# Marking the first records of equal keys: by TensorE products behind the heads of the second attention, not by VectorE in the output projection

## The chip, the core and the metric

The kernel runs on one core of one Trainium2 chip. The metric is the device time of one execution in microseconds (us). The engines are named as the profile names them: PE (TensorE; PEld is its weight load), DVE (VectorE), ACT (ScalarE), POOL (GpSimd) and SP (SyncE, which here only issues DMAs). Each engine works through its own instructions in the order of the program and waits at semaphores.

## What is computed

A graph network with 1250 nodes of 768 features and 20000 edges, in four layers; each adds its input to the layer's output and normalizes the rows. The first layer has three graph attentions and an output projection, the second is a graph convolution, the third an attention of twelve heads, the fourth sums transformed messages by relation and target node:

```python
# layer 1, at its end: three attention outputs side by side, one product
node_emb = jnp.concatenate(xs, axis=1)
return jax.nn.relu(node_emb @ W_out + b_out)
...
# layer 3: attention of 12 heads with 64 features each
w = jnp.exp(e - m[dst])
denom = jax.ops.segment_sum(w, dst, num_segments=n)
alpha = w / jnp.maximum(denom[dst], 1e-16)
msg = alpha[:, :, None] * ft[src]
...
# layer 4: mean over the edges of one relation and one target
seg = edge_type * n + dst
agg = jax.ops.segment_sum(x[src], seg, num_segments=N_REL * n)
cnt = jax.ops.segment_sum(ones, seg, num_segments=N_REL * n)
mean = agg.reshape(N_REL, n, -1) / jnp.maximum(cnt, 1.0).reshape(N_REL, n, 1)
h1 = jnp.einsum('rni,rio->no', mean, W_rel) + x @ W_root + b_rgcn
```

For layer 4 the edges lie sorted by relation in 190 tiles of 128 records. A record has three numbers: source, key (target and relation) and the target row of its message. Records of one tile with the same key are summed by a product before they are stored, so only the first of them may add to its target row. All later ones get a dummy row instead. Finding the records that have an equal key ahead of them in their tile, and writing the dummy row into them, is the step that the change moves.

## The kernel before, in words

All 1250 nodes lie in ten row tiles of 128 (`NT`), features in six chunks of 128 (`KC`), records in 190 tiles (`RT`), these in 48 batches of four (`KB`, `KEY_BATCHES`). The stages follow one another; all five engines `meet` between the large ones.

**Output projection** (`sp_wout`, `act_wout`, `dve_wout`, `pool_wout`, class `Dense`). The weight has three parts, l = 0, 1, 2, one for each attention output. For each part, ten row tiles are multiplied. For tile j, SP reads the rows (L224), PE turns them (six transposes, L265), ACT adds the bias and makes a rounded copy (L386, L393), DVE subtracts to get the low part (`low_rows`, L410), and PE multiplies (36 matmuls, `products`, L302), which waits for `low_rows` of its tile. DVE then adds the product to the sum (L1545). PE turns tile j+2 behind the product of tile j. Late in parts 0 and 1 (j from 6) DVE also splits the next part's weight chunks (L401, L402); SP loads that weight in six pieces between the row tiles (L218), and in part 2 it waits, between the first and the second row tile, until all three weights are split, then reads four pieces of the next layer's weight (L1497).

**Marking in the output projection.** POOL (`pool_same`) reads four tiles' keys, spread over all partitions, compares them with each tile's own keys (four L1397, one 128x128 compare each), multiplies with the strict triangle `tri` (L1400) and tells DVE. DVE (`dve_target`) takes the maximum of each row (L1409), tells POOL that it may go on, and sets the target row to the larger of itself and the mark times the dummy row (L1411). `TARGETS` places these calls in DVE's program: behind `low_rows` of tile j+2, three batches for each tile j < 6 and two for the others, in parts 0 and 1 (not at part 0, tile 0). POOL's one buffer `same0` holds one batch, so POOL and DVE take turns.

**Second attention** (`att2`, layer 3; class `Attention` with `narrow`). Twelve heads with ten units each. For one unit ACT writes three relu pieces to PSUM (L1297), PE adds a shift row to each (L1216), ACT takes the exponent (L1306), DVE multiplies with the counts (`weigh`, L1156), PE sums over the unit (three matmuls, L1243). Two units ahead DVE runs `maximum` (L1128). At a head's end ACT copies the sums out (L1316); PE turns them back behind unit 1 of the next head (`turn_back`, ten small transposes, L1227); DVE divides (L1167 to L1170). POOL has nothing to do in this stage.

Behind it come the norm of layer 3 (`dve_root`: L1870, L1871, ...), the root product, and 190 record tiles (`pe_rel`, L2070), the longest stage.

Of the kernel before, what the change touches and what calls it, by code (L numbers as in the profile page):

```python
# [77 lines left out]
def build(nc, a, out):  # L78
    ctx = ExitStack()
    with ctx:  # L80
# [401 lines left out]
        padrel3 = padrel.rearrange("p (k c) -> p k c", c=REC)  # L482
        dummy_row = small[:, 60:61]
        s_edges = sem("edges_in")
# [267 lines left out]
        def pool_phase1(g, step):  # L752
# [19 lines left out]
            step(g.iota(small[:, 61:62].bitcast(I32), [[0, 1]], base=NP, channel_multiplier=1))  # L772
            step(g.tensor_copy(dummy_row, small[:, 61:62].bitcast(I32)))
            step(g.memset(relrec[:, REC * RT:], 0))
            g.wait_ge(s_pads, 32)
# [208 lines left out]
        class Attention:  # L984
# [216 lines left out]
            def pe(self, pe):  # L1201
# [145 lines left out]
        key_rows = drec[:, 0:KB * P].bitcast(U16).rearrange("p (u n) -> p u n", u=2)  # L1347
        s_keys, s_keyt, s_keyst = (sem(n) for n in ("keys_ready", "keys_turned", "key_rows_stored"))
        s_keyin = [sem(f"key_rows_in{u}") for u in range(2)]
# [19 lines left out]

        same0 = xplain[:, 4 * D:4 * D + KB * P // 2].bitcast(BF16).rearrange("p (k n) -> p k n", n=P)  # L1370
        s_keyin0 = [sem(f"key_rows_in_first{u}") for u in range(2)]

        KEY_BATCHES = (RT + KB - 1) // KB
        s_same0, s_later = sem("equal_keys_marked"), sem("later_keys_found")

        def batch(b):
            return KB * b, min(KB * (b + 1), RT)

        def pool_same(g, step):

            def load(b):
                g.dma_start(key_rows[:, b % 2, :], key_batch(b)).then_inc(s_keyin0[b % 2], 16)

            step(g.tensor_copy(keys, rel3[:, :, 1]))
            g.wait_ge(s_keyst, 32)
            load(0)
            for b in range(KEY_BATCHES):
                k0, k1 = batch(b)  # L1390
                if b:
                    g.wait_ge(s_later, b)
                if k1 < RT:
                    load(b + 1)
                g.wait_ge(s_keyin0[b % 2], 16 * (b // 2 + 1))
                for w in range(k1 - k0):
                    step.count(g.tensor_scalar(same0[:, w, :], key_rows[:, b % 2, w * P:(w + 1) * P], keys[:, k0 + w:k0 + w + 1], None, ALU.is_equal))  # L1397
                step.wait()
                found = same0[:, 0:k1 - k0, :]
                g.tensor_tensor(found, found, tri[:, :].unsqueeze(1).to_broadcast([P, k1 - k0, P]), ALU.mult).then_inc(s_same0, 1)  # L1400

        def dve_target(v, step, b):

            k0, k1 = batch(b)
            later, target = small[:, 48:48 + k1 - k0], rel3[:, k0:k1, 2]
# [5 lines left out]
        TARGETS = {(l, j): 3 if j < 6 else 2 for l in range(2) for j in range(NT) if l or j}  # L1413
        TARGET_OF, at = {}, 0
        for place, count in TARGETS.items():
            TARGET_OF[place] = range(at, min(at + count, KEY_BATCHES))
            at += count
        assert at >= KEY_BATCHES

# [92 lines left out]
        def dve_wout(v, step):  # L1512
# [6 lines left out]
            for l in range(3):  # L1519
# [13 lines left out]
                for j in range(NT):  # L1533
# [31 lines left out]
        def pool_wout(g, step):  # L1565

            pool_same(g, step)
            g.wait_ge(s_split4, 3 * KC)
# [425 lines left out]
        def pool_rel(g, step):  # L1994
# [218 lines left out]
        def _(v):  # L2213
# [25 lines left out]
        def _(g):  # L2239
# [39 lines left out]
```

## Time and profile before

| | |
|---|---|
| median of 3 runs | 3975.81 us (3974.92 to 3977.04) |
| the profiled execution: its own time | 3976.65 us |
| its span, first to last instruction | 3975.1 us |
| PE busy | 3529.9 us (89%) |
| DVE busy | 1988.5 us (50%) |
| ACT busy | 1683.7 us (42%) |
| POOL busy | 2105.7 us (53%) |
| mean granted TensorE clock | 0.951 of full speed |

The stages around the change, by their first instructions: the output projection from 1111 us to about 1530 us, the second attention's heads from about 1790 us to 2220 us, the record tiles from about 2320 us.

A row of a timeline reads: start, duration, engine, line, operation, output<-inputs, shapes, how many were merged; in brackets the idle time of that engine just before and who ended it. A row of the stretches gives busy time (and number of instructions) of each engine, then the granted clock (1.00 is 2.4 GHz, 0.50 is 1.2 GHz), the DMA share and GB/s. A row of the waits: engine, line, what it waited for; us in total, times, longest. A row by line: duration in ns as min/median/max, then first and last start.

### The profile page before, as it was taken

What the parts mean: (1) busy time and instruction counts of PE and PEld (TensorE: products, weight loads), DVE (VectorE), ACT (ScalarE), POOL (GpSimd) and SP (SyncE); (2) the same over time, 40 slices, a digit from 0 to 9 for tenths busy, and PEclk for the clock granted to TensorE, in tenths of its full rate; (3) what the DMA queues carried; (4) which work ended last, traced back from release to release, by engine and by line L of the source; (5) the groups of instructions that cost most, each with busy time, mean ns of one, the idle gap of its engine ahead of it and who ended that gap; (6) DMA issues with size and microseconds to landing.
All of it is one profiled execution on the core that took longest, in us unless ns stands there. A gap on an engine that the chain in (4) does not pass through costs nothing.

```text
span 3975.1 us, 58893 instructions
## 1 busy us (share of the span) xinstructions
PE 3529.9 (89%) x18834; PEld 2986.5 (75%) x18835; DVE 1988.5 (50%) x2792; ACT 1683.7 (42%) x2913; POOL 2105.7 (53%) x1655
## 2 busy tenths in 40 slices
PE   7998867999964669956999899999999999999998
PEld 3555427999964668952333489999999999999988
DVE  8245788888533254469998542332323323321034
ACT  1113687888821122126999323333333333333221
POOL 7887874666647740000000057777777777777500
PEclk9999998999986779987999999999999999999999
DMA  5343202232242232132110367767667676675421
GB/s 184 80 112 91 54 8 74 75 92 75 77 122 54 57 94 70 56 104 71 40 40 27 130 186 178 177 155 180 167 169 179 155 180 175 159 180 107 86 96 66
DMA packets 175521, 435.20 MB, mean 109 GB/s; under 512 B 39950, under 2 KB 62501, under 8 KB 175398
## 3 DMA queue, kind: packets, MB, share of 16 engines
q0 software_dynamic: 69184, 193.10, 22.7%
q1 hardware_dynamic: 91878, 214.54, 16.8%
q10 hardware_dynamic: 14336, 26.07, 1.9%
q8 instruction: 59, 0.97, 0.1%
q14 instruction: 64, 0.52, 0.0%
HBM read 301.01 MB, written 132.24 MB: 109 GB/s over the span
## 4 chain that ended last, share of the span: by engine, by line
PE 43%; ACT 7%; DVE 2%; issue 2%; DMA 1%; POOL 0%; SPq 0%; ACTq 0%; DVEq 0%; POOLq 0%
PE ps L2070 30%; PE ps L2057 6%; ACT work L1306 3%; ACT ps L1297 3%; PE ps L1667 3%; PE ps L310 2%; PE ps L302 2%; DVE work L1128 1%; PE ps L1243 1%; DVE work L1156 0%; ACT work L1316 0%; DMA ct<-x_d 0%; PE ps L328 0%; DVE work L1170 0%; PE ps L1216 0%
## 5 line engine op out<-in xcount | busy, mean ns | idle before, releaser
L2070 PE MATMUL ps<-wsplit,xsplit 128*128 x6840 | 1234.8, 337 | 0.0
L2070 PEld LDWEIGHTS ps<-wsplit,xsplit 128*128 128x128 f32 x6840 | 1180.2, 188 | 0.0
L2110 ACT ACTIVATE ct<-ps,invs 128x768 f32<-128x768 f32 x190 | 171.3, 902 | 917.2 <-PE ps L2070 917.2
L1964 DVE CAST wsplit<-wplain 128x768 fp32r<-128x768 f32 x210 | 125.4, 597 | 854.7 <-PE ps L2070 837.6
L1306 ACT ACTIVATE work<-ps,work 128x418 f32<-128x418 f32 x720 | 438.8, 632 | 109.6 <-PE ps L1216 104.1
L302 PE MATMUL ps<-wsplit,xsplit 128*128 128x384 f32 x1800 | 364.0, 364 | 120.9 <-DVE xsplit L410 120.6
L1253 PE MATMUL ps<-hbuf,work 128*128 128x193 f32 x2400 | 455.4, 328 | 15.2 <-DVE work L1170 13.1
L2003 POOL TENSOR_TENSOR xsplit<-ct,xsplit 128x768 fp32r<-128x768 f32 x190 | 449.0, 2363 | 0.2
L302 PEld LDWEIGHTS ps<-wsplit,xsplit 128*128 128x128 f32 x1800 | 349.7, 210 | 125.6 <-DVE xsplit L410 85.8
L1253 PEld LDWEIGHTS ps<-hbuf,work 128*128 128x128 f32 x2400 | 408.3, 190 | 42.5 <-issue 16.8
L1297 ACT ACTIVATE ps<-work,lr 128x418 f32<-128x418 f32 x720 | 431.6, 634 | 5.9 <-DMA work<-lrow_d 5.9
L1156 DVE SCALAR_TENSOR_TENSOR work<-work,cnt 128x1250 f32<-128x1250 f32 x240 | 349.6, 1457 | 135.0 <-ACT work L1306 134.2
L1998 POOL DMA_INDIRECT ct<-x_d,relrec x190 | 208.0, 1095 | 326.8 <-PE ps L2057 322.9
L2020 POOL DMA_INDIRECT acc_d<-ct,relrec x190 | 342.8, 1804 | 59.0 <-issue 32.5
L1243 PE MATMUL ps<-work,hbuf 128*65 128x512 f32 x720 | 326.6, 536 | 35.7 <-DVE work L1156 31.9
L1423 POOL DMA_INDIRECT invs<-inv_d,relrec x190 | 304.9, 1605 | 67.0 <-issue 57.6
L1908 POOL DMA_DIRECT2D x_d<-work x10 | 5.4, 542 | 567.4 <-DVEq L1873 567.4
L1965 DVE TENSOR_TENSOR wsplit<-wplain,wsplit 128x768 fp32r<-128x768 f32 x210 | 291.2, 1387 | 7.3
L1216 PE MATMUL ps<-work 128*128 128x418 bf16 x720 | 248.5, 346 | 31.2 <-DMA work<-shift_d 26.8
L793 POOL DMA_INDIRECT dstrec_d<-work x160 | 221.3, 1383 | 63.8 <-issue 63.8
L793 POOL DMA_INDIRECT relrec_d<-work x160 | 225.9, 1412 | 48.8 <-issue 48.8
L1216 PEld LDWEIGHTS ps<-work 128*128 128x128 bf16 x720 | 70.2, 98 | 197.0 <-ACT ps L1297 143.4
(230 smaller groups left out, 4767.6 us busy)
## 6 DMA issues: line engine op xcount, KB each, us to landing
wplain<-in_L_gnn_W_rel SPq DMA_DIRECT2D x34, 2304.0 KB, 12.3
work<-lrow_d SPq DMA_DIRECT2D x47, 625.0 KB, 3.8
feat_d<-work ACTq DMA_DIRECT2D x30, 386.0 KB, 3.5
hbuf<-feat_d SPq DMA_DIRECT2D x60, 193.0 KB, 2.5
gat_d<-work POOLq DMA_DIRECT2D x12, 960.0 KB, 5.3
xplain<-gat_d SPq DMA_DIRECT2D x30, 384.0 KB
work<-xa_d SPq DMA_DIRECT2D x27, 384.0 KB
wplain<-x_d SPq DMA_DIRECT2D x20, 384.0 KB, 3.1
```

Of the source, the lines that this page charges most:

```text
L302: last = pe.matmul(ps[:, 4 + 2 * u + h, 0:HALF], x[:, u, c * P:(c + 1) * P], w[:, c * D + h * HALF:c * D + (h + 1) * HALF], start=(q == 0 ...
L793: g.indirect_dma_start(out=(relrec_d, dstrec_d)[which], out_offset=bass.IndirectOffsetOnAxis(addr[:, which, t:t + 1], 0), in_=(relpay[:, t ...
L1156: v.scalar_tensor_tensor(p[:, 0:N], p[:, 0:N], 1.0, cnt3[:, q % NT, 0:N], ALU.min, ALU.mult).then_inc(self.s_p, 1)
L1216: pe.matmul(ps[:, b, 0:c1 - c0], self.ones128, self.crow[h % 2][:, c0:c1], start=False, stop=True, skip_group_check=True).then_inc(self.s_ ...
L1243: last = pe.matmul(ps[0:C + 1, 3 + k, 0:n1 - n0], self.feat(h, s), p[:, n0:n1], start=(s == 0), stop=(s == NT - 1))
L1253: last = pe.matmul(ps[:, self.b0 + b, t * (C + 1):(t + 1) * (C + 1)], p[:, dt * P:(dt + 1) * P], self.feat(h, s), start=(s == 0 and t == 0 ...
L1297: act.activation(ps[:, b, 0:c1 - c0], self.Rb[h % 2][:, c0:c1], ACT.Relu, bias=lr[:, col:col + 1]).then_inc(self.s_relu, 1)
L1306: act.activation(self.p[q % 3][:, c0:c1], ps[:, b, 0:c1 - c0], ACT.Exp, bias=self.l2[:, col:col + 1], scale=1.0 - SLOPE)\
L1423: g.indirect_dma_start(out=invs[:, k:k + 1], out_offset=None, in_=inv_d, in_offset=bass.IndirectOffsetOnAxis(relrec[:, REC * k + 1:REC * k ...
L2003: g.tensor_tensor(xlo7[:, k % XW, :], xt7[:, k % 2].rearrange("p c n -> p (c n)"), xhi7[:, k % XW, :].bitcast(F32), ALU.subtract).then_inc ...
L2020: g.indirect_dma_start(out=acc_d[k % 2], out_offset=bass.IndirectOffsetOnAxis(relrec[:, REC * k + 2:REC * k + 3], 0), in_=msg7[:, k % 2, : ...
L2070: last = pe.matmul(ps[:, 4 + 2 * (u % 2) + h, 0:HALF], x[:, u, c * P:(c + 1) * P], w7[:, bass.ds(base + (lo * KC * D + c * D + h * HALF), ...
```

## The change

- POOL no longer marks in the output projection, and DVE no longer takes maxima or sets target rows there (`pool_same`, `dve_target`, `TARGETS` go).
- `pool_marks` runs when POOL enters the second attention. It works in ten groups (`MARK_HEADS`) of 20 tiles (`MARKS`): it copies 20 key columns, then compares five batches, four tiles each, with the keys read by its own DMAs, two batches ahead. No product with `tri`. Before each later group it waits until PE has used up the one before (`s_counted`).
- `pe_first` is put into `turn_back` of heads 0 to 9, behind that function's waits and ahead of its ten transposes: it waits for the group's marks and makes 20 products of a 128x128 mark tile (bf16) with one column of powers of two, into free PSUM columns of the banks used for turning back.
- `dve_targets` runs once, between the second attention and the norm of layer 3: two `tensor_scalar` over some 100 PSUM columns each (times the inverse power, at least 2.5: there is an equal key ahead), and one `scalar_tensor_tensor` over 190 target rows.
- SP waits for the ten groups ahead of the first rows of layer 3's norm, and POOL's first message store waits for the target rows. POOL makes the powers of two in the first phase (two `iota`, one copy).

```diff
@@ pool_phase1
+            step(g.iota(small[:, 56:57].bitcast(I32), [[0, 1]], base=190 * ONE, channel_multiplier=-ONE))
+            step(g.iota(doubling.bitcast(I32), [[0, 1]], base=64 * ONE, channel_multiplier=ONE))
+            step(g.tensor_copy(halving, small[:, 56:57]))
@@ turn_back
                     if h:
                         pe.wait_ge(self.s_free, self.at["free"] + self.banks * h)
+                    if h < MARK_HEADS:
+                        pe_first(pe, h)
                     for dt in range(NT):
@@
-        def pool_same(g, step):
...
-                for w in range(k1 - k0):
-                    step.count(g.tensor_scalar(same0[:, w, :], key_rows[:, b % 2, w * P:(w + 1) * P], keys[:, k0 + w:k0 + w + 1], None, ALU.is_equal))
-                step.wait()
-                found = same0[:, 0:k1 - k0, :]
-                g.tensor_tensor(found, found, tri[:, :].unsqueeze(1).to_broadcast([P, k1 - k0, P]), ALU.mult).then_inc(s_same0, 1)
-        def dve_target(v, step, b):
...
-            v.wait_ge(s_same0, b + 1)
-            step(v.tensor_reduce(later, same0[:, 0:k1 - k0, :], AX, ALU.max))
-            v.sem_inc(s_later, 1)
-            step(v.scalar_tensor_tensor(target, later, dummy_row, target, ALU.mult, ALU.max))
+        def pool_marks(g, step):
...
+            for h in range(MARK_HEADS):
+                if h:
+                    g.wait_ge(s_counted, h)
+                n = marked(h)
+                step(g.tensor_copy(head_keys[:, 0:n], rel3[:, MARKS * h:MARKS * h + n, 1]))
+                for k in range(0, n, KB):
+                    b = (MARKS * h + k) // KB
+                    g.wait_ge(s_keyin0[b % 2], 16 * (b // 2 + 1))
+                    for at in range(k, k + KB):
+                        w = at - k
+                        step.count(g.tensor_scalar(same0[:, at, :], key_rows[:, b % 2, w * P:(w + 1) * P], head_keys[:, at:at + 1], None, ALU.is_equal))
+                    step.wait()
+                    if b + 2 < KEY_BATCHES:
+                        load(b + 2)
+                g.sem_inc(s_marks, 1)
+        def pe_first(pe, h):
+            pe.wait_ge(s_marks, h + 1)
+            sums = first_sums(h)
+            for at in range(marked(h)):
+                last = pe.matmul(sums[:, at:at + 1], same0[:, at, :], halving, start=True, stop=True)
+            last.then_inc(s_counted, 1)
+        def dve_targets(v, step):
+            v.wait_ge(s_counted, MARK_HEADS)
...
+                step.count(v.tensor_scalar(later[:, half * b:half * b + n], ps[:, 6 + b, FIRST_SUM:FIRST_SUM + n], doubling, 2.5, ALU.mult, ALU.is_ge))
...
+            step(v.scalar_tensor_tensor(target, later, dummy_row, target, ALU.mult, ALU.max))
+            v.sem_inc(s_target, 1)
@@ dve_wout, pool_wout
-                    for b in TARGET_OF.get((l, j), ()):
-                        dve_target(v, step, b)
-            pool_same(g, step)
@@ sp_parts, pool_rel's add
+                sp.wait_ge(s_counted, MARK_HEADS)
+                if k == 0:
+                    g.wait_ge(s_target, 1)
@@ the programs of DVE and POOL
             att2.dve(v, step)
+            dve_targets(v, step)
             pool_heads(g, step)
             meet(g)
+            pool_marks(g, step)
             pool_root(g, step)
```

## Rows read from the trace of the kernel before

**Rows 1.** Stretches: output projection part 0, part 2, eight heads of attention.

```profile
1164.50:1266.80 102.30, 54.95 (x248) 53.01 (x246) 36.02 (x58) 12.51 (x35) 80.27 (x104) 0.73 0.18 41
1454.50:1482.10 27.60, 27.60 (x169) 27.49 (x168) 19.20 (x32) 11.92 (x32) 3.24 (x6) 1.00 0.40 128
1868.85:2129.70 260.85, 237.10 (x801) 83.31 (x800) 247.72 (x353) 257.68 (x506) 0.00 (x0) 0.99 0.12 40
```

**Rows 2.** Waits between 1111 and 1440 us, parts 0 and 1.

```profile
DVE small L1409 <- POOL xplain L1400: 164.6, 46, 5.2
PE ps L302 <- DVE xsplit L410: 115.5, 15, 16.5
```

**Rows 3.** Timeline, DVE inside one row tile of part 0.

```profile
1211.56 0.69 DVE L1409 TENSOR_REDUCE small<-xplain 128x4 f32<-128x512 bf16 x1 [4.33 <-POOL xplain L1400]
```

**Rows 4.** Timeline of PE, transposes of single row tiles.

```profile
1266.83 2.82 PE L265 MATMUL ps<-ident,xplain 128*128 128x128 f32 x12 [3.94 <-DMA xplain<-gat_d]
1294.19 0.82 PE L265 MATMUL ps<-ident,xplain 128*128 128x128 f32 x6
...
1427.07 1.54 PE L265 MATMUL ps<-ident,xplain 128*128 128x128 f32 x6 [3.62 <-DMA xplain<-gat_d]
1445.23 1.54 PE L265 MATMUL ps<-ident,xplain 128*128 128x128 f32 x6 [16.61 <-DMA xplain<-gat_d]
```

**Rows 5.** Timeline: ACT's two steps, products behind others and behind idle PE, SP.

```profile
1294.76 6.49 PE L302 MATMUL ps<-wsplit,xsplit 128*128 128x384 f32 x36
...
1435.28 1.76 SPq L1497 DMA_DIRECT2D wplain<-in_L_gnn_W  x4
1437.08 32.42 SPq L224 DMA_DIRECT2D xplain<-gat_d  x6
1446.42 8.25 PE L302 MATMUL ps<-wsplit,xsplit 128*128 128x384 f32 x36
1446.87 1.66 ACT L386 ACTIVATE xplain<-ps,hbuf 128x128 f32<-128x128 f32 x6 [15.62 <-PE ps L265]
1448.56 0.84 ACT L393 ACTIVATE xsplit<-xplain 128x768 fp32r<-128x768 f32 x1
```

**Rows 6.** Second attention: turning back, bf16 weight loads by line, waits 1868 to 2162.

```profile
1868.85 0.78 PE L1227 MATMUL ps<-ident,work 65*128 65x65 f32 x10
...
L1216 PEld LDWEIGHTS ps<-work 128*128 128x128 bf16 x720 | 70.2, 98 | 197.0 <-ACT ps L1297 143.4
...
DVE work L1156 <- ACT work L1306: 12.7, 39, 1.9
```

**Rows 7.** POOL's compares and indirect DMAs: durations by line, all of each.

```profile
L1397 POOL TENSOR_SCALAR xplain<-drec,lr x190: 592/594/1916, 1127.8 to 1434.3; 128x128 bf16<-128x128 uint16 x190
...
L1423 POOL DMA_INDIRECT invs<-inv_d,relrec x190: 954/1566/2645, 597.7 to 1101.4; - x190
```

**Rows 8.** Timeline, POOL beside DVE, in the first attention and the output projection.

```profile
699.64 1.46 DVE L1156 SCALAR_TENSOR_TENSOR work<-work,cnt 128x1250 f32<-128x1250 f32 x1 [0.96 <-ACT work L1306]
699.80 2.13 POOL L1423 DMA_INDIRECT invs<-inv_d,relrec  x1 [0.30 <-issue]
701.02 1.45 DVE L1128 CUSTOM_DVE_ANT_0 work<-mask,work 128x1250 f32<-128x1250 bf16 x1
...
1235.65 4.19 POOL L1397 TENSOR_SCALAR xplain<-drec,lr 128x128 bf16<-128x128 uint16 x4
1239.63 0.96 DVE L410 TENSOR_TENSOR xsplit<-xplain,xsplit 128x768 fp32r<-128x768 f32 x1 [0.23 <-DVE hbuf L1545]
...
1285.06 1.91 DVE L410 TENSOR_TENSOR xsplit<-xplain,xsplit 128x768 fp32r<-128x768 f32 x2 [0.23 <-DVE relrec L1411]
1285.45 3.66 POOL L1397 TENSOR_SCALAR xplain<-drec,lr 128x128 bf16<-128x128 uint16 x4
```

**Rows 9.** Timeline, DVE in the record stage, held beside a POOL product.

```profile
2374.89 3.56 DVE L1965 TENSOR_TENSOR wsplit<-wplain,wsplit 128x768 fp32r<-128x768 f32 x1
```

**Rows 10.** Timeline, DVE's first step behind the last head.

```profile
2219.11 0.17 DVE L1167 TENSOR_SCALAR work<-ps 128x10 f32<-128x10 f32 x1 [3.82 <-PE ps L1227]
```

More of the change, by code:

```diff
@@ L482, in build @@
         padrel3 = padrel.rearrange("p (k c) -> p k c", c=REC)
-        dummy_row = small[:, 60:61]
+        dummy_row, halving, doubling = small[:, 60:61], small[:, 58:59].bitcast(BF16)[:, 0:1], small[:, 57:58]
         s_edges = sem("edges_in")
@@ L773, in pool_phase1 @@
             step(g.tensor_copy(dummy_row, small[:, 61:62].bitcast(I32)))
+            ONE = 1 << 23
+            step(g.iota(small[:, 56:57].bitcast(I32), [[0, 1]], base=190 * ONE, channel_multiplier=-ONE))
+            step(g.iota(doubling.bitcast(I32), [[0, 1]], base=64 * ONE, channel_multiplier=ONE))
+            step(g.tensor_copy(halving, small[:, 56:57]))
             step(g.memset(relrec[:, REC * RT:], 0))
@@ L1347, in build @@
         key_rows = drec[:, 0:KB * P].bitcast(U16).rearrange("p (u n) -> p u n", u=2)
-        s_keys, s_keyt, s_keyst = (sem(n) for n in ("keys_ready", "keys_turned", "key_rows_stored"))
+        s_keys, s_keyt, s_keyst, s_target = (sem(n) for n in ("keys_ready", "keys_turned", "key_rows_stored", "target_rows"))
         s_keyin = [sem(f"key_rows_in{u}") for u in range(2)]
@@ L1368, in key_batch @@
             return keyrow_d[bass.ds(KB * b, KB), :].rearrange("k p -> (k p)").partition_broadcast(P)
-        same0 = xplain[:, 4 * D:4 * D + KB * P // 2].bitcast(BF16).rearrange("p (k n) -> p k n", n=P)
-        s_keyin0 = [sem(f"key_rows_in_first{u}") for u in range(2)]
         KEY_BATCHES = (RT + KB - 1) // KB
-        s_same0, s_later = sem("equal_keys_marked"), sem("later_keys_found")
-        def batch(b):
-            return KB * b, min(KB * (b + 1), RT)
-        def pool_same(g, step):
+        MARKS, MARK_HEADS = 5 * KB, 10
@@ new lines, in build, with first_sums, marked @@
+        s_marks, s_counted, s_keyin0 = sem("equal_keys_marked"), sem("equal_keys_summed"), [sem(f"key_rows_in_first{u}") for u in range(2)]
+        same0 = xplain[:, KC * D - 4 * D:KC * D - 4 * D + MARKS * P // 2].bitcast(BF16).rearrange("p (k n) -> p k n", n=P)
+        head_keys = small[:, 20:20 + MARKS]
+        FIRST_SUM = (NT // 2) * (D // 12 + 1)
+        def first_sums(h):
+            return ps[:, 6 + h // 5, FIRST_SUM + MARKS * (h % 5):FIRST_SUM + MARKS * (h % 5 + 1)]
+        def marked(h):
+            return min(MARKS, KB * KEY_BATCHES - MARKS * h)
@@ L1383, in load @@
+        def pool_marks(g, step):
             def load(b):
                 g.dma_start(key_rows[:, b % 2, :], key_batch(b)).then_inc(s_keyin0[b % 2], 16)
-            step(g.tensor_copy(keys, rel3[:, :, 1]))
             g.wait_ge(s_keyst, 32)
[L1388 to L1395, printed above, removed]
-                for w in range(k1 - k0):
-                    step.count(g.tensor_scalar(same0[:, w, :], key_rows[:, b % 2, w * P:(w + 1) * P], keys[:, k0 + w:k0 + w + 1], None, ALU.is_equal))
-                step.wait()
-                found = same0[:, 0:k1 - k0, :]
-                g.tensor_tensor(found, found, tri[:, :].unsqueeze(1).to_broadcast([P, k1 - k0, P]), ALU.mult).then_inc(s_same0, 1)
@@ L1402, in dve_target @@
-        def dve_target(v, step, b):
-            k0, k1 = batch(b)
-            later, target = small[:, 48:48 + k1 - k0], rel3[:, k0:k1, 2]
-            v.wait_ge(s_same0, b + 1)
-            step(v.tensor_reduce(later, same0[:, 0:k1 - k0, :], AX, ALU.max))
-            v.sem_inc(s_later, 1)
-            step(v.scalar_tensor_tensor(target, later, dummy_row, target, ALU.mult, ALU.max))
-        TARGETS = {(l, j): 3 if j < 6 else 2 for l in range(2) for j in range(NT) if l or j}
-        TARGET_OF, at = {}, 0
@@ L1415, in build @@
[L1415 to L1418, printed above, removed]
+            for b in range(2):
+                load(b)
+            for h in range(MARK_HEADS):
[13 more added lines that the diff above has]
+                g.sem_inc(s_marks, 1)
@@ new lines, in pe_first @@
+        def pe_first(pe, h):
[6 more added lines that the diff above has]
+            v.wait_ge(s_counted, MARK_HEADS)
+            later = att2.junk[:, 0:RT]
+            half = MARKS * MARK_HEADS // 2
+            for b, n in enumerate((half, RT - half)):
+                step.count(v.tensor_scalar(later[:, half * b:half * b + n], ps[:, 6 + b, FIRST_SUM:FIRST_SUM + n], doubling, 2.5, ALU.mult, ALU.is_ge))
+            step.wait()
+            target = rel3[:, 0:RT, 2]
+            step(v.scalar_tensor_tensor(target, later, dummy_row, target, ALU.mult, ALU.max))
+            v.sem_inc(s_target, 1)
```

## The prediction

> **What bounds the kernel now.** I read the busy shares by stage first, then the waits of the output projection, then its timeline, then the second attention, where the work goes.
>
> The stretch of 102.30 us in part 0 runs from the transposes of row tile 5 to the first transposes of part 1. PE is busy for half of it, DVE for a third, ACT for an eighth, POOL for 80.27 us [rows 1]. So PE is not the bound there. The waits say who is: DVE stands 164.6 us for POOL's product with the triangle, 46 times, and PE stands 115.5 us for DVE's `low_rows` [rows 2]. DVE works in order. While it waits for a mark (4.33 us in a batch that meets no other work [rows 3]) it cannot make the low part that PE needs next. POOL and DVE take turns over one buffer, so a batch costs a round trip, and three of them stand in one row tile. Part 2 has no marks, and there four row tiles take 27.60 us, 6.9 us each, with PE busy throughout and a granted clock of 1.00 (2.4 GHz throughout) against 0.73 in part 0 (part of it at 1.2 GHz) [rows 1]. That is the tempo to expect once the marks are gone.
>
> The second attention is another matter. Eight heads take 260.85 us, 32.6 us each. ACT is idle for 0.4 us of a head, DVE for 1.6, PE for 3.0, POOL is never busy [rows 1]. ACT is the bound, with the two others right behind. That is where the marks go.
>
> **What leaves the output projection.** I replace each piece between two transposes by what part 2 shows.
> - Part 0, tile 5 to the first transposes of part 1: 102.3 us now. Then: four tiles of 6.9 us, two last products of 6.5 us [rows 5], and the first read of the next part, 3.9 us [rows 4]: 44.5 us. Saved 57.8.
> - Part 1, first transposes to those of tile 2: 27.4 us now [rows 4]. Then: transposes 1.5, ACT's two steps 1.66 and 0.84, `low_rows` 0.96 [rows 8], a product behind an idle PE 8.25 [rows 5]: 13.3 us. Saved 14.1.
> - From there to the first transposes of part 2: 132.9 us now [rows 4]. Then seven tiles of 6.9, two products of 6.5, a read of 3.6: 64.9 us. Saved 68.0.
> - Part 2, first to second tile: 18.2 us now [rows 4]. SP waited there until DVE had split the last weight, issued four weight reads in 1.76 us and only then the rows, which took 8.15 us to be turned [rows 4, 5]. DVE will have split in time, so SP's wait goes and its queue stays: the second tile is turned 0.4 + 1.76 + 8.15 us after the first read's issue, and the first tile 3.6 us after it, which leaves 6.7 us. Saved 11.5.
>
> Together 151.4 us. It agrees with the waits: 115.5 us of PE's idle time, and the rest from products that ran at a lower clock and from SP. What is late next there is PE itself: DVE's own work for a tile is the addition and `low_rows`, about 1 us each, and late in a part two splits of a cast and a subtraction, at most 1 us each; together 6 us, under 6.9. The two reads that SP issues for each tile (rows, weight piece) are the same that already ran beside the tempo of 6.49 us for a product in part 1 [rows 5]. I put plus or minus 5 us on the sum.
>
> **What comes into the second attention.**
> - PE: 20 products of one column behind a bf16 weight load. The trace has no such product. From above, 98 ns for such a load [rows 6], 1.96 us for 20; from below, ten small transposes in 0.78 us [rows 6], 1.56 us for 20. I take 1.6. It cannot be a gain, since the work stands ahead of the next unit on PE. What of it shows? Nothing, if PE's 3.0 idle us of a head took it up; all, if not. It comes in one block, and ACT's next exponents wait for PE's shift rows, which run at most two units ahead. ACT has 0.4 us of idle time. I take 1.2 us a head, ten heads: **12 us** (0 to 20).
> - POOL, group by group: the buffer is free only when PE has used it, so groups 1 to 9 must each be made within one head. Group 0 has the time from the stage's start, over 70 us. Alone, 20 compares of 0.594 us [rows 7] and some six short issues and copies of about the same would take 15.6 us (an estimate from the compare). They are not alone: DVE runs two operations of 1.46 us in each unit, both with two inputs in SBUF. In the first attention an indirect DMA of POOL, 0.95 us at its shortest [rows 7], takes 2.13 beside that pair: it ends 0.83 us after the first operation's end, though the second had by then begun [rows 8]. So POOL gets in at the border of two DVE operations. One compare for each operation is 20 x 1.46 = 29 us, plus PE's 1.6, against 32.6 us. It just fits, and I take 1.3 us of lateness for each of nine groups, DVE's own delays included: **12 us** (0 to 60, see the rivals). When PE waits for marks, its next unit is queued behind that wait, then ACT's exponents, then DVE.
> - DVE, behind the last head: three short operations and their waits, between 0.17 us each [rows 10] and the 0.69 us of a larger reduction [rows 3]: 0.5 to 2.1 us, all on the path to layer 3's norm. I take **1.1 us**.
> - At nothing: SP's new wait (SP reads those rows only behind head 11, a head later than PE's tenth group), POOL's wait at its first message (the targets are written a stage earlier), three one-column operations of POOL in the first phase (POOL waits there for DVE's addresses; 1.8 us if it did not, at a compare's price), and the triangle products, which are not made any more.
>
> Sum against the profiled execution: 3976.65 - 151.4 + 12 + 12 + 1.1 = 3850.4 us. The median of the runs is 0.8 us below that execution, so **3850 us**.
>
> A rule of the Trainium skill speaks against the new place. "SBUF — State Buffer", section "Who interferes with whom", says that a VectorE instruction with two SBUF inputs and a GpSimd instruction that reads SBUF exclude each other, and that the one that starts second is blocked for the whole of the first. The trace agrees in part: POOL's DMA waited behind DVE's operation [rows 8], but a DVE subtraction of 0.96 us that began in the last 0.2 us of a POOL compare was not prolonged [rows 8]. The rival on the shared lock below is what the rule would make of this kernel.
>
> **The rivals.**
> - *POOL is starved.* When two subtractions of DVE ran back to back (1.91 us for two), the first of four compares passed neither at the border nor early, and the four took 3.66 us instead of 2.4 [rows 8]. If POOL gets in only where DVE pauses, it has the 39 waits for ACT in nine heads [rows 6], four or five a head, and the division and short steps: perhaps 12 of 20. The others wait until PE stands and DVE runs dry, about one unit (3.3 us) and six compares (3.6 us): 6.9 us for each of nine groups, 62 us in place of 12: 3900 us. Against it: the border in the first attention, with the same two operations.
> - *The compares hold DVE.* In the record stage a DVE subtraction took 3.56 us instead of 0.96 beside a two-input product of POOL [rows 9]. If each compare held DVE for its whole 0.594 us, that is 11.9 us a head, less DVE's 1.6 idle us: 10.3 x 10 = 103 us, with PE's block hidden in it: 3929 us. Against it: the subtraction that began in a compare and took its usual 0.96 us.
> - *Slower: POOL and the heads exclude each other.* If marks advance only while PE stands, each of nine groups costs its whole time. It turns slower at (151.4 - 13) / 9 = 15.4 us a group. That is what a group takes alone; at the 1.05 us that a compare took beside DVE's splits (4.19 us for four [rows 8]) it is 24.6 us a group: 4059 us. Against it: no row shows POOL kept out for more than about two DVE operations.
> - *The projection does not reach part 2's tempo.* If products stay at the 8.25 us of a PE that was idle [rows 5], the 15 quick products of the sum lose 1.76 us each, 26 us: 3877 us. Against it: the 6.49 us already seen in part 1 between two marked tiles.
>
> **How the numbers follow.** The forecast 62%, with a range of its own from 3832 to 3876 (PE's block 0 to 20, lateness 0 to 20, the gain 5 either way). Starved 20%, the held DVE 7%, slower 3%, a slow projection 8%. For 8 in 10 I take 3832 to 3902: it holds the forecast, the slow projection and most of the starved case; it leaves out the held DVE, the slower case, and some of either end. A measurement of this kernel can tell some 0.2% (8 us) from no change: faster 0.96, same 0.01, slower 0.03.
>
> **What would show it.** Right: in parts 0 and 1 transposes every 6.9 us, a clock near 1.00, no wait of PE for `low_rows`; heads of about 35 us; PE's wait for POOL under 2 us a head. Wrong: heads of 39 us and long waits for marks (starved), DVE's 1.46 us grown (held), products of 8 us (clock). The prediction is wrong altogether if the heads grow by more than the 15 us a head that the projection gives back.

## The result and the profile after

| | before | after |
|---|---|---|
| median, us | 3976.43 | 3878.27 |
| the runs | 3974.92 to 3978.92 | 3876.07 to 3881.33 |
| ratio, 95% interval | | 0.9753 (0.9736 to 0.9770) |
| profiled execution, us | 3976.65 | 3876.07 |
| granted TensorE clock, mean | | 0.962 |

The change saves 98 us. The prediction was 3850 us with a range of 3832 to 3902. The sign, the place of the gain and the range held; the time came out 28 us above the forecast, and 2 us above the narrower range (3832 to 3876) that the prediction gave the forecast by itself.

The two profiled executions differ by 100.6 us. I cut them at two marks that both have: PE's turning back of the second attention's first head, and that of its last.

| stretch | before, us | after, us | difference | predicted |
|---|---|---|---|---|
| start to the first turning back | 1868.9 | 1713.6 | -155.2 | -151.4 |
| first to last turning back | 349.4 | 400.4 | +51.0 | +24 |
| from there to the end | 1756.8 | 1760.4 | +3.6 | +1.1 |

**The output projection** does what was expected. First a window in its part 0, the answer to the first line of [rows 1], then one in part 2 and the heads. The columns are length, busy us of PE, PEld, DVE, ACT and POOL with their instructions, granted clock, DMA share, GB/s.

```profile
1150.00:1184.00 34.00, 34.00 (x209) 33.87 (x208) 11.53 (x13) 12.51 (x35) 0.00 (x0) 1.00 0.25 81
1460.00:1480.00 20.00, 20.00 (x118) 20.00 (x117) 10.51 (x18) 2.28 (x4) 1.08 (x2) 1.00 0.22 79
1713.12:2057.81 344.69, 290.05 (x1081) 105.10 (x1080) 281.08 (x393) 291.09 (x568) 314.87 (x222) 0.92 0.17 48
```

In this window of part 0 PE is now busy throughout at a clock of 1.00 (2.4 GHz); in [rows 1] it was busy for half the time at 0.73. Its transposes, in the timeline, answer to [rows 4]:

```profile
1208.07 2.23 PE L265 MATMUL ps<-ident,xplain 128*128 128x128 f32 x12 [3.51 <-DMA xplain<-gat_d]
1212.62 8.12 PE L302 MATMUL ps<-wsplit,xsplit 128*128 128x384 f32 x36 [2.31 <-DVE xsplit L410]
1220.58 0.82 PE L265 MATMUL ps<-ident,xplain 128*128 128x128 f32 x6
...
1285.38 1.54 PE L265 MATMUL ps<-ident,xplain 128*128 128x128 f32 x6 [3.12 <-DMA xplain<-gat_d]
1291.67 1.54 PE L265 MATMUL ps<-ident,xplain 128*128 128x128 f32 x6 [4.75 <-DMA xplain<-gat_d]
```

Part 1 begins at 1208.07, part 2 at 1285.38, and part 2's second tile at 1291.67 instead of 1445.23 [rows 4]: 153.6 us earlier.

**The second attention** is the third window, nine heads of 38.3 us in the mean instead of 32.6 [rows 1]. Every engine but POOL has become idler: ACT, which was idle for 0.4 us of a head [rows 1], now stands for 53.6 of 344.7 us. The waits between 1700 and 2070 us (who waits, for whom, us in total, times, longest) say for whom:

```profile
PE ps L1423 <- POOLq L1414: 32.6, 5, 8.3
...
ACT work L1312 <- PE ps L1220: 53.2, 19, 9.9
```

L1423 is the product of a mark with the powers of two, L1414 POOL's signal that a group is marked. PE waits for marks before five of the nine later groups; ACT waits for PE's shift rows, 53.2 us, about as much as the heads grew. The compares (L1410) are slow. The groups of instructions by line give busy us and the mean ns of one:

```profile
L1410 POOL TENSOR_SCALAR xplain<-drec,small 128x128 bf16<-128x128 uint16 x192 | 298.5, 1565 | 6.9 <-DMA drec<-keyrow_d 4.3
```

The durations by line are min/median/max in ns, then the first and last start:

```profile
L1410 POOL TENSOR_SCALAR xplain<-drec,small x192: 590/608/3104, 1637.6 to 2049.7; 128x128 bf16<-128x128 uint16 x192
```

A mean of 1565 ns from a median of 608 and a maximum of 3104: there are two kinds. 108 compares took 0.6 us, the other 84 took 2.0 to 3.1, most of them about 2.9. This is one of the slow kind in the timeline, beside DVE's weighting (L1160) and maximum (L1132):

```profile
1721.85 1.54 DVE L1160 SCALAR_TENSOR_TENSOR work<-work,cnt 128x1250 f32<-128x1250 f32 x1
1722.31 2.83 POOL L1410 TENSOR_SCALAR xplain<-drec,small 128x128 bf16<-128x128 uint16 x1
1723.31 1.45 DVE L1132 CUSTOM_DVE_ANT_0 work<-ct,work 128x1250 f32<-128x1250 bf16 x1
1724.69 0.08 DVE L1132 DVE_READ_ACCUMULATOR2_ANT work<- 128x1 f32 x1
1724.69 1.53 DVE L1160 SCALAR_TENSOR_TENSOR work<-work,cnt 128x1250 f32<-128x1250 f32 x1
```

The compare starts in the weighting, is still there when the maximum has taken over at 1723.31, and ends 0.38 us after the maximum's end. It needs one pair of DVE's for one mark. In that group only 14 of 20 were done within 32.4 us of the group's start. What the lateness does, in the timeline at the second group, with a window of the ten transposes (the clock is the third number from the end):

```profile
1754.37 0.67 PE L1423 MATMUL ps<-small,xplain 128*128 128x1 bf16 x20 [8.27 <-POOLq L1414]
1754.90 1.33 PE L1233 MATMUL ps<-ident,work 65*128 65x65 f32 x10
1756.02 1.92 PE L1249 MATMUL ps<-work,hbuf 128*65 128x512 f32 x2
1757.72 0.56 PE L1220 MATMUL ps<-work 128*128 128x418 bf16 x1
1758.38 0.61 ACT L1312 ACTIVATE work<-ps,work 128x418 f32<-128x418 f32 x1 [9.94 <-PE ps L1220]
...
1754.30:1756.20 1.90, 1.83 (x31) 1.86 (x32) 0.00 (x0) 0.00 (x0) 1.50 (x4) 0.50 0.20 41
```

PE stands 8.27 us; the ten transposes behind it take 1.33 us instead of 0.78 [rows 6], at a clock of 0.50 (1.2 GHz), and ACT has stood 9.94 us when it gets its next row. The 20 products themselves take 0.67 us. Last, the three DVE steps behind the last head (two of L1434, one of L1437) take 0.54 and 0.48 us; the next step starts 1.52 us behind the division, where it started 0.34 us behind it before. In this section and the next, line numbers are those of each run's own kernel, so the same line moves by a few.

### The profile page after: what moved, and what is told of

The parts are those of the page before. It is cut to its first block, busy times and chain, and to the rows that moved or that the text cites. A ratio compares the mean times of both kernels' runs of the same rounds, so it can differ in the third digit from the quotient of the medians.

```text
span 3874.4 us, 59093 instructions
## 1 busy us (share of the span) xinstructions
PE 3519.8 (91%) x19026; PEld 2968.0 (77%) x19027; DVE 1948.6 (50%) x2699; ACT 1684.3 (43%) x2913; POOL 2210.9 (57%) x1621
## 4 chain that ended last, share of the span: by engine, by line
PE 50%; POOL 7%; issue 3%; ACT 3%; DVE 2%; DMA 1%; SPq 0%; ACTq 0%; POOLq 0%; DVEq 0%
PE ps L2090 30%; PE ps L2077 7%; POOL xplain L1410 6%; PE ps L1684 5%; PE ps L302 4%; PE ps L310 2%; ACT work L1312 1%; ACT ps L1303 1%; POOL drec L1395 1%; PE ps L328 0%; PE ps L1249 0%; PE ps L1816 0%; DMA ct<-x_d 0%; DMA xplain<-gat_d 0%; DMA drec<-keyrow_d 0%
## 5 line engine op out<-in xcount | busy, mean ns | idle before, releaser
L2090 PEld LDWEIGHTS ps<-wsplit,xsplit 128*128 128x128 f32 x6840 | 1179.2, 188 | 0.0
L1160 DVE SCALAR_TENSOR_TENSOR work<-work,cnt 128x1250 f32<-128x1250 f32 x240 | 352.4, 1468 | 160.4 <-ACT work L1312 159.3
L1249 PE MATMUL ps<-work,hbuf 128*65 128x512 f32 x720 | 337.9, 553 | 32.3 <-DVE work L1160 30.3
L302 PE MATMUL ps<-wsplit,xsplit 128*128 128x384 f32 x1800 | 334.4, 344 | 12.7 <-DVE xsplit L410 11.9
L302 PEld LDWEIGHTS ps<-wsplit,xsplit 128*128 128x128 f32 x1800 | 320.6, 194 | 14.6 <-DVE xsplit L410 7.5
L1410 POOL TENSOR_SCALAR xplain<-drec,small 128x128 bf16<-128x128 uint16 x192 | 298.5, 1565 | 6.9 <-DMA drec<-keyrow_d 4.3
```

Source lines behind the costliest of these rows:

```text
L302: last = pe.matmul(ps[:, 4 + 2 * u + h, 0:HALF], x[:, u, c * P:(c + 1) * P], w[:, c * D + h * HALF:c * D + (h + 1) * HALF], start=(q == 0 ...
L1160: v.scalar_tensor_tensor(p[:, 0:N], p[:, 0:N], 1.0, cnt3[:, q % NT, 0:N], ALU.min, ALU.mult).then_inc(self.s_p, 1)
L1249: last = pe.matmul(ps[0:C + 1, 3 + k, 0:n1 - n0], self.feat(h, s), p[:, n0:n1], start=(s == 0), stop=(s == NT - 1))
L1410: step.count(g.tensor_scalar(same0[:, at, :], key_rows[:, b % 2, w * P:(w + 1) * P], head_keys[:, at:at + 1], None, ALU.is_equal))
L2090: last = pe.matmul(ps[:, 4 + 2 * (u % 2) + h, 0:HALF], x[:, u, c * P:(c + 1) * P], w7[:, bass.ds(base + (lo * KC * D + c * D + h * HALF), ...
```

## The experiments

My theory at this point: POOL's compares wait out DVE's operations, the groups are late, and PE's standing costs some 50 us (theory 1). The rivals: the 20 products and DVE's lengthening (theory 2), or the key loads (theory 3).

**no_marks.** The marks are taken out of both places: POOL's loop, PE's products and the waits on them; all records go to spare rows.

```diff
-            pool_marks(g, step)
...
-                    if h < MARK_HEADS:
-                        pe_first(pe, h)
```

> The kernel after, without any mark, sum or key load in either place: every record is counted as a repeat, so all go to spare rows; GpSimd, TensorE and the waits of the second attention have nothing left of the change. The kernel after takes 3878.3 us and its second attention is 52.7 us longer in nine heads than that of the kernel before. Theory 1 (GpSimd's compares wait for VectorE's pairs, the groups come late, and TensorE's stall costs the rest) and theory 2 (the 20 products themselves, and VectorE's longer operations, cost it) both expect heads of 32.4 us and 3878 - 53 = 3823 to 3826 us. If the heads stay above 34 us, the growth has nothing to do with the marks.

Measured: 3823.7 us, 0.9607 of the kernel before (0.9580 to 0.9635), heads of 32.40 us. So the gain by itself is some 153 us (157 against the 3980.4 us of the kernel before that ran beside it), and the marks cost some 55 us where they are now; of these, 52.6 us lie between the first and the last turning back. The stretch behind the last head is 2.5 us longer than before here too; that is not the marks', and I have not followed it.

**half_compares.** Two compares of a batch instead of four. All 20 tiles are set to one once, the target rows do not use the sums, and the rest stays.

```diff
-                    for at in range(k, k + KB):
+                    for at in range(k, k + KB // 2):
```

> The kernel after with only the first two compares of each batch of four, ten in a group instead of 20; all 20 tiles are set to one once at the start, all 20 products run, key loads and waits stay (the equal keys of half the tiles are not found, all records go to spare rows). In the unstalled first group of the kernel after, 14 compares ended within 32.4 us. Theory 1: ten fit under a head, so TensorE waits for marks under 2 us in all, heads of 32.4 to 33.2 us, 3826 to 3832 us. Theory 2 (the products or VectorE's lengthening): products and half the lengthening stay, 3850 to 3878 us. Theory 3 (key loads late): the loads are the same, 3870 to 3878 us.

Measured: 3833.4 us. PE waits for no mark. The 20 products, the loads and the waits are all there, so theories 2 and 3 fall for the main part. But it is 1.4 us above the range given. Six heads take 34.1 to 34.2 us, not 32.4, while the marks are made. What these 1.7 us are is taken up with late_shift, below.

**write_only.** The compare becomes a `memset` of the same tile.

```diff
-  step.count(g.tensor_scalar(same0[:, at, :], key_rows[...], head_keys[:, at:at + 1], None, ALU.is_equal))
+  step.count(g.memset(same0[:, at, :], 1.0))
```

> The kernel after with each compare replaced by a GpSimd operation that writes the same 128x128 tile and reads nothing (all marks are one, so nearly all records go to spare rows); loads, waits and products stay. In the kernel after a compare took 0.6 us where VectorE paused and 2.8 to 3.1 us beside its pairs, 1.565 in the mean. Theory 1 in the form that reading is what waits: the writes take 0.5 to 0.7 us each, groups ready long before the head ends, 3826 to 3834 us. Theory 1 in the form that any GpSimd access to SBUF waits: bimodal as before, 3870 to 3880 us. Theory 2 and 3: 3870 to 3878 us, however short the writes are.

Measured: 3822.2 us, heads of 32.42 us, as without any mark. The durations of all 192, min/median/max:

```profile
L1410 POOL MEMSET xplain<- x192: 194/206/225, 1636.1 to 1976.8; 128x128 bf16 x192
```

So none of these writes waited for DVE, and 20 products a head cost nothing that can be seen. It is the compare's reading that waits.

**gap.** DVE waits for its own weighting before the next maximum, so that there is a pause inside the pair.

```diff
+                    if self.narrow and taken < upto:
+                        v.wait_ge(self.s_p, self.at["p"] + q + 1)
```

> The kernel after, in which VectorE waits in the second attention for its own weighting to be complete before it starts the next maximum, so that there is a pause between the two operations of a pair; nothing is left out. Theory 1 (a compare passes only where VectorE pauses, and two operations of a pair follow without a pause): a compare now passes twice a pair, 1.3 to 1.6 us each at the worst, 20 take under 31 us, TensorE's waits for marks fall from 32.6 us to under 6; VectorE pays some 0.06 to 0.1 us for each of 20 pauses a head, 1.2 to 2 us, 12 heads 14 to 24 us, so 3838 to 3852 us. If the pause makes no difference to the compares (a compare waits for something else): waits stay at 33 us and the time is 3885 to 3900 us.

Measured: 3884.6 us, PE's waits for marks 29.5 us, the compares 1502 ns in the mean. My expectation missed: the pause cost 0.22 us (no run shows the 0.06 to 0.1 that I had put), there are ten a head and not 20, and compares still got through once a pair. The timeline shows where:

```profile
1770.34 1.46 DVE L1132 CUSTOM_DVE_ANT_0 work<-ct,work 128x1250 f32<-128x1250 bf16 x1 [0.22 <-DVE work L1160]
1770.56 3.00 POOL L1412 TENSOR_SCALAR xplain<-drec,small 128x128 bf16<-128x128 uint16 x1
1771.72 0.08 DVE L1132 DVE_READ_ACCUMULATOR2_ANT work<- 128x1 f32 x1
1771.72 1.46 DVE L1160 SCALAR_TENSOR_TENSOR work<-work,cnt 128x1250 f32<-128x1250 f32 x1
...
1773.40 1.46 DVE L1132 CUSTOM_DVE_ANT_0 work<-ct,work 128x1250 f32<-128x1250 bf16 x1 [0.22 <-DVE work L1160]
```

The compare does not end at the border without a pause (1771.72) but behind the new pause (1773.18 to 1773.40). The pause that DVE used to have after the maximum, where it waited for ACT, is gone: one pause a pair, as before, only elsewhere. So this run did not test what it was meant to.

**two_gaps.** Pauses at both borders: the edit of gap, and this one.

```diff
+                    if self.narrow:
+                        v.wait_ge(self.s_max, self.at["max"] + min(taken, NT * H))
                     weigh(q)
```

> The kernel after with VectorE waiting for its own last operation at both borders of a pair (weighting, maximum), not at one; nothing left out. In the run with one pause of 0.22 us the compare ended 0.16 us behind it and none passed at the other border, where the weighting began before the maximum had ended. Theory 1: with two pauses a compare passes at each, 1.5 to 1.75 us each instead of 2.9 to 3.1, 20 take 31 to 35 us with their loads, TensorE's waits for marks fall from 32.6 us to under 10; the pair takes 1.46 + 1.46 + 2 x 0.22 = 3.36 us on VectorE, which makes heads of 35 to 37 us, 3855 to 3885 us in all. If a compare waits for something else than the pause, the mean stays above 2.6 us beside pairs, the waits stay at 25 to 35 us, and the time is 3890 us or more.

Measured: 3860.8 us, 17.5 us faster than the kernel after, though DVE now works longer. PE waits for no mark; a compare passes at every border. Its durations:

```profile
L1414 POOL TENSOR_SCALAR xplain<-drec,small x192: 590/1563/1819, 1637.3 to 2024.2; 128x128 bf16<-128x128 uint16 x192
```

One of them in the timeline, through the border behind the weighting:

```profile
1799.69 1.50 DVE L1160 SCALAR_TENSOR_TENSOR work<-work,cnt 128x1250 f32<-128x1250 f32 x1
1800.10 1.57 POOL L1414 TENSOR_SCALAR xplain<-drec,small 128x128 bf16<-128x128 uint16 x1
...
1801.42 1.46 DVE L1132 CUSTOM_DVE_ANT_0 work<-ct,work 128x1250 f32<-128x1250 bf16 x1 [0.23 <-DVE work L1160]
```

The worst compare falls from 3104 to 1819 ns. Theory 1 holds in its main point: the lateness of the marks is what the heads pay for.

**constant_compare.** What in the compare has to wait? Here it compares with a constant, not with the key of its own partition.

```diff
-  key_rows[...], head_keys[:, at:at + 1], None, ALU.is_equal
+  key_rows[...], 5.0, None, ALU.is_equal
```

> The kernel after with each compare made against a constant instead of the partition's own key: the same 128x128 read and write, but no operand from a second place (equal keys are not found, all records go to spare rows). Writing alone cost nothing (3822 us). Theory 1 in the form that any read of SBUF by GpSimd waits out VectorE's pair: 0.6 us or 2.0 to 3.1 us as in the kernel after, 3868 to 3882 us. If only the second operand waits: under 0.8 us each, 3822 to 3830 us.

Measured: 3839.9 us, between the two forms. A compare waits, but for one border only, and for any border. Durations:

```profile
L1410 POOL TENSOR_SCALAR xplain<-drec x192: 527/1376/1782, 1639.3 to 2002.3; 128x128 bf16<-128x128 uint16 x192
```

One in the timeline:

```profile
1793.91 1.57 DVE L1132 CUSTOM_DVE_ANT_0 work<-ct,work 128x1250 f32<-128x1250 bf16 x1
1794.49 1.38 POOL L1410 TENSOR_SCALAR xplain<-drec 128x128 bf16<-128x128 uint16 x1
1795.41 0.08 DVE L1132 DVE_READ_ACCUMULATOR2_ANT work<- 128x1 f32 x1
1795.41 1.53 DVE L1160 SCALAR_TENSOR_TENSOR work<-work,cnt 128x1250 f32<-128x1250 f32 x1
```

The weighting begins at 1795.41 before the maximum has ended (its end is at 1795.48), and the compare still gets in there. So no pause is needed. That changes the theory: not "a compare passes where DVE pauses", but "each read from a separate place gets in at one border": one for the tile, and one more for the key. In the kernel after, all 84 slow compares end behind the second border that they meet, and at 24 of these DVE did not pause (that of 1722.31 above: second border at 1724.69, no pause). Where DVE does pause, both reads get in at once (two_gaps).

**two_operands.** A test of that: a second operand from the own partition, a one.

```diff
-  head_keys[:, at:at + 1], None, ALU.is_equal
+  head_keys[:, at:at + 1], ones[:, 0:1], ALU.is_equal, ALU.mult
```

> The kernel after with a second per-partition operand in each compare (the mark is multiplied by a one from the same partition); nothing left out. The runs so far: a compare with a constant passed at one border of two VectorE operations (at most 1.78 us), one with a key of its own partition at every second border (2.83 to 3.10 us), also where no VectorE pause stood at that border. Theory 5a (every per-partition operand is read in an entry of its own, ahead of the tile): three borders, 4.2 to 4.6 us beside pairs, waits for marks of 60 us and more, 3900 to 3940 us. Theory 5b (the per-partition operands are read together, one entry for them and one for the tile): two borders as before, 2.8 to 3.1 us, 3870 to 3890 us. If a compare waited for a pause of VectorE and not for a number of borders, also 2.8 to 3.1 us.

Measured: 3900.3 us, waits for marks 53.6 us in eight groups, a little under what 5a expected. Durations:

```profile
L1410 POOL TENSOR_SCALAR xplain<-drec,small,ones x192: 779/801/4575, 1644.6 to 2070.8; 128x128 bf16<-128x128 uint16 x192
```

Where DVE ran without a pause, a compare passed at the third border, in the timeline:

```profile
1745.74 1.42 DVE L1160 SCALAR_TENSOR_TENSOR work<-work,cnt 128x1250 f32<-128x1250 f32 x1
1745.88 4.52 POOL L1410 TENSOR_SCALAR xplain<-drec,small,ones 128x128 bf16<-128x128 uint16 x1
1747.07 1.46 DVE L1132 CUSTOM_DVE_ANT_0 work<-ct,work 128x1250 f32<-128x1250 bf16 x1
1748.45 0.08 DVE L1132 DVE_READ_ACCUMULATOR2_ANT work<- 128x1 f32 x1
1748.45 1.46 DVE L1160 SCALAR_TENSOR_TENSOR work<-work,cnt 128x1250 f32<-128x1250 f32 x1
1749.82 1.55 DVE L1132 CUSTOM_DVE_ANT_0 work<-ct,work 128x1250 f32<-128x1250 bf16 x1
```

The borders are at 1747.07, 1748.45 and 1749.82; the compare ends at 1750.40. Beside pairs with a pause of 0.25 us behind the maximum it took 3.0 to 3.1 us, two borders, since two reads fit into such a pause. 5a stands; 5b, and a wait for a pause alone, do not explain the three borders. One rival is left: the edit adds a second operation (the product) as well as a second read, and no run has the second operation with a constant. That it is the reads that count is what fits all three forms; it is not shown apart from this.

**late_shift.** The 1.7 us that a head of half_compares takes too long. There a small cast of DVE in the shift of the next head took 0.30 us beside two compares, against 0.17 us in write_only, and PE's pause there once a head (it waits for a weighting) 1.92 us instead of 1.75. Then PE's clock falls and ACT waits. In the timeline of half_compares:

```profile
1839.34 1.20 POOL L1411 TENSOR_SCALAR xplain<-drec,small 128x128 bf16<-128x128 uint16 x2
1839.51 0.30 DVE L1151 CAST work<-work 128x10 bf16<-128x10 f32 x1
...
1841.67 1.07 PE L1249 MATMUL ps<-work,hbuf 128*65 128x512 f32 x2 [1.92 <-DVE work L1160]
1844.87 0.61 ACT L1312 ACTIVATE work<-ps,work 128x416 f32<-128x416 f32 x1 [0.80 <-PE ps L1220]
```

Two windows of the same head, the granted clock being the third number from the end:

```profile
1814.60:1842.00 27.40, 25.09 (x105) 8.96 (x103) 25.56 (x39) 26.84 (x53) 24.27 (x16) 1.00 0.17 44
1842.90:1846.60 3.70, 3.70 (x9) 1.31 (x8) 2.85 (x5) 2.81 (x7) 0.00 (x0) 0.54 0.33 113
```

The test: no marks at all, but one cast in that chain done twice.

```diff
                     step(v.tensor_copy(b[1], self.d))
+                    step(v.tensor_copy(b[1], self.d))
```

> The kernel without marks, with one of VectorE's small casts in the shift of each head of the second attention done twice: 0.17 us and the 0.03 us ahead of it, so the once-a-head pause of TensorE (1.75 us in the run that only writes, 1.92 us in the run of half the compares) becomes some 1.95 us. Theory 4 (with half the compares, a VectorE operation held for 0.13 us lengthens this pause, TensorE's granted clock then falls to half for some 3.6 us, and ScalarE waits): the clock falls in each head, heads of 34.0 to 34.4 us, 11 to 12 heads x 1.7 = 19 to 21 us on 3823.7, so 3841 to 3845 us. If the lateness were paid as it is: 12 x 0.2 = 2.4 us, 3826 us, clock at 1.00 throughout.

Measured: 3829.6 us, between the two. PE's pause is 1.96 to 1.98 us in nine of the ten heads and 2.15 in one. In two heads the clock falls, and these take 34.1 us; the other heads take 32.2 to 32.5 us or, the last ones, less. A window of one of the two:

```profile
1778.80:1781.00 2.20, 2.20 (x6) 1.09 (x5) 1.95 (x3) 1.32 (x4) 0.00 (x0) 0.50 0.80 270
```

0.50 is the lower level, 1.2 GHz. So where the clock falls behind this pause, a head does cost 1.7 us more: that is shown. What else decides whether it falls is open: behind pauses of 1.91 to 1.92 us it fell in six of eight heads of half_compares, behind 1.97 us in six of eight of constant_compare, behind 1.89 to 1.95 in four of nine of the kernel after, behind 1.95 to 2.51 in one of eight of two_operands, behind 1.96 to 2.15 in two of ten here, and behind 1.75 to 1.77 in no head of no_marks or write_only. The kernel before has one head with a pause of 2.00 us; there it fell, and the head took 34.3 us.

**marks_in_projection.** What the experiments point to: marks beside a DVE that seldom runs pair behind pair, and without DVE in the chain. POOL's compares return to the output projection, in groups of eight in a ring of 16 tiles. PE sums a group in each pass, six passes later. DVE has no part until the threshold.

```diff
+        def pool_mark(g, step, k):
+            if k >= 2:
+                g.wait_ge(s_counted, k - 1)
...
+        def pe_first(pe, d, j, k):
...
+            pe.wait_ge(s_marks, k + 1)
+            for at in range(8 * k, 8 * k + 8):
+                last = pe.matmul(first_sum(at), same0[at % 16], halving, start=True, stop=True)
```

> Nothing left out. GpSimd's compares go back into the output projection, where half of them took 594 ns in the kernel before, but VectorE has no part in them: 24 groups of eight tiles in a ring of 16, eight one-column products by TensorE in each of the passes 7 to 30, placed six passes behind the earliest marks; the threshold follows the first convolution. The second attention has nothing of it. Theory 1: heads of 32.4 us, and the projection pays 24 x 8 products of 0.032 us, 6.2 us, and 1.2 us of the threshold: 3824 + 7 = 3831 us (3824 to 3835). If GpSimd is late there as well (8 compares of over 0.9 us in a pass of 6.9 us), TensorE waits for marks in the projection and the time is 3840 to 3870 us.

Measured: 3835.4 us (3833.6 to 3839.7), 0.9645 of the kernel before (0.9629 to 0.9661), so 43 us below the kernel after. The heads are at 32.4 us. 155 of the 192 compares take 0.6 us, the mean is 722 ns, and PE waits for no mark. It is some 12 us above no_marks, and all of that lies ahead of the heads: a pass takes 7.19 us instead of 6.90, which makes 24 x 0.29 = 7 us, PE's waits for row tiles are 36.0 us where no_marks has 28.7, and those for `low_rows` 4.0 us where it has 6.2. The key loads run at that time; that they delay the rows is argued, not shown.

## Why the prediction was right, and where it was off

The kernel is faster for the reason given, and the gain was right piece by piece. The cost in the second attention was not: 51.0 us instead of 24. The range held because it had been drawn to take in most of the starved case; by the prediction's own signs (heads of 39 us, long waits for marks, against 35 us and under 2 us a head) the starved case is what came, with heads of 38.3 us and 3.6 us of waits a head. And the miss is only 28 us because 12 us for PE's block, which turned out to cost nothing, and a gain 3.8 us larger than put stood against the lateness. That part is luck.

**The projection, -151.4: right.** Measured 153.6 up to part 2's second tile; its four pieces saved 58.8, 14.9, 68.1 and 11.9 us, each within 1 us of the sum's. The windows of part 2 carried over to the parts with marks: 6.9 us a tile, clock 1.00, and PE's wait for `low_rows` fell from 115.5 [rows 2] to 11.7 us. The rival that the projection stays slow is out.

**PE's block, 12 us: mis-sized.** I took 1.6 us for 20 products, from weight loads of 98 ns and small transposes [rows 6]. It took 0.64 to 0.67 us, the products 25 to 27 ns apart: the row of a load's duration is not the distance between two loads. And the write_only run shows that nothing of it is seen: 0 in place of 12.

**POOL's lateness, 12 us: the step that failed.** "POOL gets in at the border of two DVE operations" was read from an indirect DMA [rows 8]. For an operation with one read it is right: the constant compare took 1.38 us there. A compare against its partition's key has two reads, and needed two borders. That is 14 to 16 compares in 32.4 us for a group that begins beside a busy DVE, not 20, and it made the "starved" rival's consequence come true by another mechanism. That rival had put 12 of 20 and 62 us; measured were 14 to 16 of 20 and some 51 us. It had taken all nine groups as late. Only five were, since while PE stands DVE runs dry, and POOL then makes eight or nine compares at 0.6 us for the next group, which is late by 5.0 us or not at all.

How the 53.2 us of ACT's waits are made up: PE stood 32.6 us for marks; each of five times it took ACT 1.7 us more to get a row from a PE at the lower clock, 8.4 us; its next row was late too, 0.7 to 1.4 us each time, 5.5 us. Another 5.9 us are four falls of the clock behind PE's once-a-head pause, which had grown from 1.76 to 1.95 us, as in half_compares; the rest is under 1 us. One of the four:

```profile
1823.60:1826.00 2.40, 2.40 (x4) 0.87 (x5) 2.40 (x3) 1.87 (x6) 2.40 (x2) 0.52 0.10 20
```

**The held DVE: nearly out.** DVE's weighting took 1483 ns in the heads against 1456 before, the maximum 1452 against 1454. A weighting that meets a compare is held for 0.1 us or so (1.54 us for that of 1721.85), not for 0.594. But 0.13 us in the wrong place lengthens PE's pause, and then the clock may fall: 1.7 us a head.

**The exclusion: out.** PE waited at most 8.3 us for a group, and marks did advance beside the heads.

**DVE's targets, 1.1 us: right.** The next step starts 1.2 us later than before. The rest of the +3.6 us behind the last head is not explained; no_marks has 2.5 us there without any mark. The three setup operations cost nothing, as put: the projection's first transposes start at 1111.4 us, before at 1111.5. What SP's wait costs no run shows apart from that stretch.

Of the rule that the prediction weighed: the Trainium skill, "SBUF — State Buffer", section "Who interferes with whom", also says that a GpSimd instruction that only writes SBUF does not contend with VectorE's second input; write_only agrees (225 ns at most). That the second to start is blocked for the whole of the first is only half of what these runs show: a compare with a key stayed blocked through the first operation and the one behind it, 2.83 us, while DVE was held for 0.1 us.

## What to carry to other kernels

Before moving small GpSimd work under a VectorE that runs operations with two SBUF inputs back to back, count the reads of one instruction, the per-partition operand among them, and the borders of the VectorE operations in the time that you have; the busy share of VectorE does not say it. A duration is carried from one instruction to another only if they have the same operands. If the work can go beside a stage whose VectorE pauses, with no engine of the critical chain waiting for it tile by tile, it can be much cheaper: here some 12 us instead of some 55.

## What the runs showed of the hardware

- A GpSimd compare of 128x128 took 527 ns with a constant (constant_compare), 590 with one per-partition operand (the kernel after), 779 with two and a product (two_operands), alone; beside VectorE operations of 1.46 us with two SBUF inputs and no pause 1.38, 2.83 and 4.52 us: it ended behind the first, the second and the third border.
- A GpSimd write of the same tile took 194 to 225 ns, beside the same operations too (write_only).
- A VectorE wait on its own preceding operation made a pause of 0.22 us, and compares with a key, which otherwise needed two borders, passed at one with this pause (two_gaps).
- 20 TensorE products of one column, each with a 128x128 bf16 load of its own, started 25 to 27 ns apart in the kernel after, where such a load shows 95 to 108 ns.
- Behind a TensorE pause of 1.9 to 2.0 us, once in a head that had run at 2.4 GHz, the granted clock fell to 1.2 GHz in six of eight heads of two runs, in four of nine of the kernel after, in two of ten of late_shift and in one of eight of two_operands; behind pauses of 1.75 us it did not fall. One fall cost a head 1.7 us (late_shift).
